# Projecting the keys, values and sums ahead of the feed-forward's second product

**Profiler page.** How to read it: one execution, slowest core, us unless ns; L and a number is a source line. 1 busy time by engine, 2 the same in 40 slices (tenths; PEclk the granted TensorE clock), 3 DMA queues, 4 the chain that set the end, 5 groups by cost and what they waited for, 6 DMA issues and landing times. The chain is left out here.

```text
span 4817.0 us, 99362 instructions
## 1 busy us (share of the span) xinstructions
PE 3639.7 (76%) x17128; PEld 2694.8 (56%) x17129; DVE 3576.9 (74%) x5494; ACT 1886.9 (39%) x4155; POOL 3085.3 (64%) x2969
## 2 busy tenths in 40 slices
PE   8874548888899999278888999995656666666666
PEld 6431236666667676156666666774445555444544
DVE  6732267777888886477878888874799898888866
ACT  3441213334344455033343454453333333334343
POOL 0042067777777774577777777763677777777653
PEclk9886768899999999588999999997677766666766
DMA  3462557777777673567766777663556655555442
GB/s 118 161 164 69 135 162 205 217 216 206 211 228 220 206 221 121 157 210 216 225 208 203 238 228 219 218 187 99 160 174 192 178 171 175 179 167 162 143 141 70
DMA packets 384186, 864.68 MB, mean 180 GB/s; under 512 B 160913, under 2 KB 173671, under 8 KB 384118
## 3 DMA queue, kind: packets, MB, share of 16 engines
q0 software_dynamic: 232080, 680.08, 48.5%
q1 hardware_dynamic: 151720, 183.05, 11.5%
q10 hardware_dynamic: 318, 0.84, 0.1%
HBM read 791.89 MB, written 143.30 MB: 194 GB/s over the span
## 5 line engine op out<-in xcount | busy, mean ns | idle before, releaser
L1243 POOL DMA_INDIRECT kv<-kv_dram,idx x2616 | 2735.1, 1046 | 990.5 <-issue 722.1
L1792 PE MATMUL ps_acc<-kv,ident 128*128 x5232 | 1349.9, 423 | 55.7 <-DVE kv L1411 42.6
L1792 PEld LDWEIGHTS ps_acc<-kv,ident 128*128 128x128 f32 x5232 | 1115.9, 216 | 316.8 <-issue 140.3
L1307 DVE TENSOR_TENSOR kv<-kv,ps_q 128x1024 f32 x654 | 786.5, 1215 | 310.0 <-DMA kv<-kv_dram,idx 252.0
L1312 DVE TENSOR_REDUCE sc<-kv 128x32 f32 (+2 forms) x654 | 784.1, 1211 | 15.3 <-DVE kv L1307 13.1
L1411 DVE TENSOR_TENSOR kv<-kv,ps_q x654 | 753.4, 1215 | 3.2 <-DVE sm L1534 3.2
L1620 ACT COPY agg<-ps_acc 128x256 f32<-128x256 f32 x147 | 54.7, 372 | 1445.3 <-issue 736.4
L1786 PE MATMUL ps_acc<-acc_scaled,ident 128*128 128x256 f32 x306 | 145.9, 573 | 424.0 <-DVE acc_scaled L1375 424.0
L1843 PE MATMUL ps_big<-xnaT,w_ffn 128*128 128x128 f32 x3136 | 375.2, 278 | 2.8 <-ACT xnaT L1683 2.8
L1843 PEld LDWEIGHTS ps_big<-xnaT,w_ffn 128*128 128x128 f32 x3136 | 359.1, 193 | 14.8 <-issue 3.7
L1856 PE MATMUL ps_w<-w_ffn,shared 128*128 128x256 f32 x1568 | 364.7, 386 | 0.0
(11 more groups left out here) (215 smaller groups left out, 4807.9 us busy)
## 6 DMA issues: line engine op xcount, KB each, us to landing
rec_dram<-rec_out SPq DMA_DIRECT2D x98, 512.0 KB, 4.5
rec_in<-rec_dram SPq DMA_DIRECT2D x98, 512.0 KB, 5.5
kv<-kv_dram,idx POOLq DMA_INDIRECT x2616, 3.7
rec_by_node<-rec_in SPq DMA_DIRECT2D x49, 512.0 KB
windows<-kv SPq DMA_DIRECT2D x49, 384.0 KB, 2.4
kv_dram<-rec_in SPq DMA_DIRECT2D x49, 256.0 KB
rec_out<-in_x SPq DMA_DIRECT2D x48, 128.0 KB
w_ffn<-in_L_gnn_w SPq DMA_DIRECT2D x4, 1024.0 KB, 7.1
```

What stands on the lines that cost most here:

```text
L1243: pool.indirect_dma_start(kv[:, u * W + slot, :], None, kv_dram[l], bass.IndirectOffsetOnAxis(ap=idx[:, u, slot:slot + 1], axis=0), bounds ...
L1307: nc.vector.tensor_tensor(at, at, q, ALU.mult).then_inc(s["mul"], 1)
L1792: mm = nc.tensor.matmul(ps_acc[:, 0:D], ident[:], at[:, :, slot, :].rearrange("p a d -> p (a d)"), start=False, stop=False, skip_group_che ...
```

**Timings so far.**

| what | value |
|---|---|
| median of 3 runs | 4816.59 us |
| the profiled execution's own time | 4818.76 us |
| its span | 4817.0 us |
| granted TensorE clock, mean of the span | 0.828 |
| TensorE matmuls | 3639.7 us busy (76%), 17128 |
| VectorE | 3576.9 us busy (74%) |
| ScalarE | 1886.9 us busy (39%) |
| GpSimd | 3085.3 us busy (64%) |
| gathers of keys and values (L1243) | 2616, 1046 ns each |

**Task.**

```python
for l in range(2):
    xn = layernorm(h, ln1_g[l], ln1_b[l])
    q, k, v = xn @ wq[l] + bq[l], xn @ wk[l] + bk[l], xn @ wv[l] + bv[l]
    scores = einsum('ehd,ehd->eh', q[dst], k[src]) * scale
    attn = segment_softmax(scores, dst)
    agg = segment_sum(attn[:, :, None] * v[src], dst)
    h = h + agg.reshape(n, TD) @ wo[l] + bo[l]
    xn2 = layernorm(h, ln2_g[l], ln2_b[l])
    h = h + gelu(xn2 @ w1[l] + b1[l]) @ w2[l] + b2[l]
```

**Change tried.** TensorE's two projections, of the next layer's keys and values of block b-3 (`next_kv`, untyped layers only) and of the sums of block b-1 (`project_sums`), come before `feed_out(b - 2)`, the second product of the feed-forward, instead of after it. `next_kv` now comes first of the two. The separate wait on `xTs2` goes; `next_kv` itself waits on the same value. In the third layer `project_sums` follows `turn_sums` as before.

```diff
                         if exists(b - 2) and not typed:
                             feed_forward(b - 2)
                         if exists(b - 1):
                             turn_sums(b - 1)
+                        if exists(b - 3) and not typed:
+                            next_kv(b - 3)
+                        if exists(b - 1):
+                            project_sums(b - 1)
                         if exists(b - 2) and not typed:
                             feed_out(b - 2)
-                        if exists(b - 3) and not typed:
-                            pe.wait_ge(s["xTs2"], b - 2)
-                            settle(pe)
-                        if exists(b - 1):
-                            project_sums(b - 1)
-                        if exists(b - 3) and not typed:
-                            next_kv(b - 3)
                         if exists(b):
                             counts = blocks.next(b)
                             k, chunk0, filled = last_round(counts)
```

**Predicted.** GpSimd's gathers bound most blocks of the first two layers, TensorE the last; four-chunk blocks 85 us, three-chunk 70, longer 0 to 10, clock about 10, third layer unchanged: about 165 us more, 4980 us, 8 in 10 between 4900 and 5040.

**Outcome.** The edit cost 5.4% of the run time.

The kernel got slower: 5072.98 us (median of 8 runs, 5068.84 to 5079.03) against 4815.96 us (8 runs), a ratio of 1.0536 with a 95% interval of 1.0525 to 1.0548, 257 us. The direction was forecast; the size was not, since 5073 us lies above the range of 4900 to 5040 us.

The account below looks back on a forecast made before the run.

Parts of the forecast that it names:

- GpSimd's gathers bound the long blocks: First two layers, blocks of five or more chunks: they stay bound by GpSimd's gathers and cost 0 to 10 us more.
- the loop of TensorE and VectorE takes over in four-chunk blocks and lengthens three-chunk blocks: First two layers: four-chunk blocks reach about 26 us, 85 us in all; three-chunk blocks gain about 3.5 us each, 70 us.
- A loop of about 22.6 us for the four-chunk block: Four-chunk blocks before the change: TensorE's loop takes about 22.6 us; 3.0 to 3.5 us more makes it the bound.
- 18 gathers at 1.3 us: Four-chunk blocks before the change: GpSimd's gathers set the block's length, put at 23.2 us.
- TensorE, idle more, may lose clock, about 10 us: TensorE, idle more, may lose clock as in the stretch of 0.91 at 84% busy, costing about 10 us.
- the delay is the length of the moved work, 3.5 us: Feed-forward's second product ends about 3.5 us later after the first began, 11.4 us instead of 7.9, behind the moved projections.
- The way to the other side: Gathers' lead absorbs four-chunk delays, projections save their cost in last blocks: 4805 us; chances faster 0.05, within 0.2% 0.06.

**Why the prediction was right in direction and too small in size.**

**The main cause.** The feed-forward's second product ends about 3.9 us later after the first one's start (11.75 us in a four-chunk block, 7.89 before), because TensorE runs its instructions in program order and two projections now stand in front of it. VectorE reads it 12.0 us after the first product began, 8.3 before, and its wait for it between 700 and 3600 us grew from 67.0 to 417.8 us. Behind that read hangs the chain that closes the loop: moments, deviation, scales, normalised rows, weights, TensorE's sums, the next first product. The longer idle time also lets TensorE's clock fall, which lengthens that same loop. With TensorE kept busy by products that nobody reads, and the order unchanged, the kernel took 4965.94 us, a ratio of 1.0309 to the kernel before, against 1.0536: the clock made 2.3 points, some 100 to 110 us of the 257 (98.5 by the lengths of the blocks, 107 by the medians), and the order about 150.

**That GpSimd's gathers bound the long blocks: right.** Blocks of five chunks or more cost 1 and 8 us more in the two layers, for 0 to 10 forecast. GpSimd stays 77% busy there, and with the clock raised to 1.00 the second layer's still took 28.7 us.

**That the loop of TensorE and VectorE takes over in four-chunk blocks and lengthens three-chunk blocks: right, and near in size for a steady clock, in part by luck.** The forecast had four-chunk blocks at about 26 us and three-chunk blocks 3.5 us longer, 85 and 70 us. With the clock held four-chunk blocks took 25.1 and 26.0 us (first and second layer, from 23.5) and three-chunk blocks 3.5 and 3.9 us more than before; the four-chunk blocks cost 78 us in all, the shorter ones 76. The sum fits better than its terms: the first layer took 70 us more, the second 86. A loop of about 22.6 us for the four-chunk block, to which 3.0 to 3.5 us were added, was too long: with the clock held a fourth chunk adds 1.7 us to the loop, so on the 19.9 and 20.4 us of the three-chunk blocks before it is about 21.6 and 22.1 us, by estimate, and the change added 3.5 and 3.9 us to it. And 18 gathers at 1.3 us make 23.4 us, not 23.2; the blocks measured 23.5.

**The step that failed: "TensorE, idle more, may lose clock, about 10 us".** It measured about 100 us: 254.5 us more in the two layers with the clock as it fell, 156 with it held. That it would lose clock was right; the cost was too small by a factor of ten. The prediction took the clock of a stretch that was about as busy (0.91 at 84%) and gave no working for the 10 us. But that was a stretch bound by the gathers, where the fall costs next to nothing: such blocks took 28.7 us at a clock of 1.00 too. In the blocks that the change hands over to TensorE the low clock falls on the work that closes the loop: the transposes and sums up to the next first product took 11.15 us in a four-chunk block of the kernel after, and 8.95 us at the full clock (10.2 and 8.95 us in the second layer). The difference, 2.2 and 1.3 us, is just what the block got shorter when TensorE was kept busy: 27.3 to 25.1 us, and 27.3 to 26.0. The mean clock from 1500 to 1600 us went from 0.95 to 0.86. TensorE waited 2.3 us ahead of the transposes (3.4 in the second layer), once per block, and the clock was at the lower of its two levels, 1.2 and not 2.4 GHz, for 6.8 of each 27.3 us, which can cost 3.4 us of work at most; 2.2 and 1.3 us of it lengthened the chain. With the keys and values alone ahead, a wait of 2.23 us in each block left the clock full for 120 us on end, so the wait's length alone does not decide it; what does was not isolated. The Trainium skill shows a case of this (TensorE: Matmul & The Clock Gate, HAM oscillation): a wait of about 3 to 5 us for a DMA, in every step of a loop over tiles, puts the clock down in every step. The traces agree in the pattern, as the clock fell once in each four-chunk block and no longer with the filling; they differ in size, as here it fell with waits of 2.3 us.

**That the delay is the length of the moved work, 3.5 us: right to about 0.4 us, but only one of two bounds that happened to be equal.** With the keys and values alone ahead the kernel took 4958.65 us, with the sums alone 5101.65 us, more than with both, although the sums' projection is the shorter one. TensorE reaches the projection of the sums before ScalarE has copied the transposed sums, a copy that stands behind eight Gelus and the start of the next sum, and which ended 6.5 us after the first product began. So the second product starts 8.0 us after the first whether or not the keys and values go ahead too; these only fill the wait. With that copy moved between the Gelus the kernel with the sums ahead took 4886.22 us. The prediction read the moved work as one stretch of 3.5 us and did not look for what each part waits on; that the number came out close (3.9 us) is luck, since the work and the wait were nearly equal (0.29 us of wait left with both moved). The Trainium skill puts the ground rule in Trainium Architecture — The Big Picture (Inside one NeuronCore): each engine follows its own stream of instructions, and engines meet only at semaphores. The trace agrees: all of ScalarE's Gelus came to stand ahead of TensorE's second product through one semaphore, while the product itself needs them only one by one.

**The way to the other side** (the gathers' two rounds of lead absorb the delay) did not come: a delay that returns in every block uses up the lead. In the four-chunk block of the timeline GpSimd waits 3.94 us until TensorE's sums free the buffer, and from 1300 to 1700 us such waits make 40.7 us, against 1.2 in the kernel before. GpSimd fell from 77% to 65% busy in the four-chunk blocks.

**What to carry to other kernels.**

When an engine with an in-order stream gets work put ahead of a step, ask for each moved piece which semaphore it waits on and what stands ahead of that in the other engine's stream: here the short piece that waited late (5101.65 us) cost more than the long one that was ready (4958.65 us). Where a change makes TensorE the bound and gives it idle time in every block, price the fall of its clock on the work of the loop, not on the stretch's mean busy share; filling the idle time with products that nobody reads is a cheap way to measure that price. And a slower loop costs nothing in the stretches that another engine bounds, so size a change by stretch.

**What the runs showed that was not expected.**

- TensorE's clock can fall in every block although TensorE is 87% busy and waits only 2.3 to 3.4 us in one piece. With five unread products per block, 1.66 us of idle time ahead of the transposes was left in the second layer; the clock still fell in nearly every block, which stayed at 27.3 us. With three more, 0.37 us was left, the clock stayed at 1.00 and the block took 26.0 us. But with the keys and values alone ahead and a wait of 2.23 us in each block of the first layer, the clock stayed at 1.00 from 1430 to 1550 us, and fell in other blocks with the same wait: no limit on the idle time can be read from these runs.
- Half as much time at the low clock was worth nothing. With five unread products the clock of the second layer was low for 3.4 us of each block and not for 6.8, yet the way from the transposes to the next first product took 10.2 us as before. Of the 3.4 us that were won, 2.3 had lain in TensorE's wait ahead of the transposes; the 0.6 us of work that the rest could have cost went mostly into a wait of 0.43 us for VectorE's weighted values. What was left lay on the sums (the 32 products took 8.41 us, at the full clock 7.14).
- The low clock need not fall on the same piece of work. With the sums alone ahead, where TensorE waited 2.5 us for ScalarE's copy, it hit the second product itself in some blocks: 5.41 us for 3.72.
